# A ternary feed-forward as a pipeline of token tiles, with both ternary weight sets made inside earlier stages

## What was changed

The three matrices of the first feed-forward are loaded during `l0`, and their sums, scales, clips and ternary codes are made there, by ScalarE and GpSimd between the steps of `l0`. Stage `f0` then has tokens on partitions and runs a software pipeline: in step n it does gate and up of tile n+1, two of the butterfly passes and a transpose of tile n, the Hadamard matmuls of tile n-1 (256 columns, two per output pair, which takes in the third butterfly), and quantise, transpose, down and residual of tile n-2. The weights of the last feed-forward are loaded and coded in `m1`, transposed in 12 of its 15 tiles, stored to DRAM, and read back at the start of `f3`. At the ends of `c1`, `a2` and `a3` the layer norms of 7 of the 8 token tiles are done before the stage is over; the eighth is done at the start of the next stage. Two jobs of `c1` change their slot. In this diff the removed lines of `f0` are left out, since they stand in the kernel above.

```diff
+        def ln_tiles(e, first, last):
+            own = slice(first, last)
+            for i in range(first, last):
                 ins = e.bn_stats(st6[:, i, :], xt[:, i, :])
             dve_step(e, ins)
-            for i in range(NT):
+            for i in range(first, last):
                 ins = e.bn_aggr(mv[:, i, :], st6[:, i, :])
             dve_step(e, ins)
-            dve_step(e, e.tensor_scalar(ve[:, :], mv[:, :, 1], LN_EPS, None, ALU.add))
-            rsqrt(e, dve_step, rstd[:, :], ve[:, :], [NT])
-            for i in range(NT):
+            dve_step(e, e.tensor_scalar(ve[:, own], mv[:, own, 1], LN_EPS, None, ALU.add))
+            rsqrt(e, dve_step, rstd[:, own], ve[:, own], [last - first])
+            for i in range(first, last):
                 e.tensor_scalar(yt[:, i, :], xt[:, i, :], mv[:, i, 0:1], rstd[:, i:i + 1],
                                 ALU.subtract, ALU.mult).then_inc(y_ready, 1)
+
+        def ln_dve(e):
+            ln_tiles(e, 0, NT)
...
@@ -352,6 +364,11 @@
             e.dma_start(lnsc[:, :], a["l0_ln_scale"].unsqueeze(0).broadcast_to([P, D])).then_inc(l0_in, 16)
             e.wait_ge(trig_f, 3)
             e.dma_start(a["a3_trig"], trig[:, :, :, :]).then_inc(trig_in, 16)
+            e.wait_ge(trig_in, 80)
+            e.dma_start(f0hd[:, :], a["hadamard"]).then_inc(f0_in, 16)
+            for n, w in enumerate(("f0_gate", "f0_up")):
+                e.dma_start(f0w[:, n, :].rearrange("p (k i) -> p k i", k=KC), a[w].rearrange("(k p) i -> p k i", p=P)).then_inc(f0_in, 16)
+            e.dma_start(f0w[:, 2, :].rearrange("p (j d) -> p j d", j=FJ), a["f0_down"].rearrange("(j p) d -> p j d", p=P)).then_inc(f0_in, 16)

         L0_IN = 16 * 8

...
+                if i == 3:
+                    e.wait_ge(f0_su, 1)
+                    ins = e.matmul(ps[:, 7, 500:503], onesf[:, :], f0c[:, 0:3], start=True, stop=True, skip_group_check=True)
...
+            def f0_sum(n):
+                if n == 0:
+                    e.wait_ge(f0_in, 64)
+                e.activation(f0q[:, n, :], f0w[:, n, :], ACT.Abs, accum_out=f0c[:, n:n + 1]).then_inc(f0_r, 1)
+                if n == 2:
+                    e.wait_ge(f0_r, 3)
+                    e.sem_inc(f0_su, 1)
+
+            def f0_scaled(n):
+                e.wait_ge(f0_sc, 1)
+                e.activation(f0w[:, n, :], f0w[:, n, :], ACT.Identity, scale=f0c[:, 6 + n:7 + n], bias=f0c[:, 10:11]).then_inc(f0_r, 1)
+
+            def f0_ternary(n):
+                e.wait_ge(f0_qd, n + 1)
+                e.activation(f0q[:, n, :], f0w[:, n, :], ACT.Identity, bias=f0c[:, 11:12]).then_inc(f0_q, 1)
...
+                if i < 3:
+                    f0_sum(i)
+                if 4 <= i < 7:
+                    f0_scaled(i - 4)
+                if i >= 6:
+                    f0_ternary(i - 6)
...
+            def f0_clipped(n):
+                e.wait_ge(f0_r, 4 + n)
+                e.tensor_scalar(f0w[:, n, :], f0w[:, n, :], ROUND - 1.0, ROUND + 1.0, ALU.max, ALU.min).then_inc(f0_qd, 1)
...
+        f0w = nc.alloc_sbuf_tensor_at("f0_w", [P, 3, FJ * D], F32, offset=END - 24 * 1024)
+        f0q = nc.alloc_sbuf_tensor_at("f0_w_ternary", [P, 3, FJ * D], BF16, offset=END - 36 * 1024)
         f0x = m("f0_x_int", [P, NT, D], BF16)
         f0xT = m("f0_xT_int", [P, KC, N], BF16)
-        f0A = m("f0_inter_a", [P, FJ, N], F32)
-        f0Z = nc.alloc_sbuf_tensor_at("f0_inter_b", [P, FJ, N], F32, offset=m.at)
-        f0g = nc.alloc_sbuf_tensor_at("f0_gate", [P, 2, 512], F32, offset=m.at)
-        f0s = nc.alloc_sbuf_tensor_at("f0_silu", [P, 2, 512], F32, offset=m.at + 4096)
-        assert m.at + FJ * N * 4 <= END
-
-        m2 = Map(nc, ARENA, ARENA + 3 * FJ * D * 4)
-        f0z32 = m2("f0_z_rounding", [P, FF0], F32)
...
+        def f0_tile(n, lag):
+
+            return n - lag if 0 <= n - lag < NT else None
+        F0_STEPS = range(-1, NT + 3)
...
+            def gate_or_up(i, r):
+                if i:
+                    e.wait_ge((f0_si, f0_us)[r], i)
+                for half in range(2):
                     for kc in range(KC):
+                        at_ = kc * FF0 + half * 512
+                        ins = e.matmul(ps[:, 2 * r + half, :], f0xT[:, kc, i * P:(i + 1) * P], f0q[:, r, at_:at_ + 512],
+                                       start=(kc == 0), stop=(kc == KC - 1))
+                ins.then_inc(f0_gu, 1)
+            def inter_turned(i):
+                e.wait_ge(f0_bf, i + 1)
+                if i >= 2:
+                    e.wait_ge(f0_zt, i - 1)
+                    e.wait_ge(f0_ou, i - 1)
+                for j in range(FJ):
+                    ins = e.transpose(ps[:, 6 + j // 4, (j % 4) * P:(j % 4 + 1) * P], f0A[:, i % 2, j * P:(j + 1) * P], identf[:, :])
+                ins.then_inc(f0_tp, 1)
+            def hadamard(i):
+                e.wait_ge(f0_te, i + 1)
                 if i:
+                    e.wait_ge(f0_rd, i)
+                for j in range(FJ):
+                    c = j // 2 * 2 * P
+                    ins = e.matmul(ps[:, 4 + c // 512, c % 512:c % 512 + 2 * P], f0T[:, i % 2, j, :], f0hd[:, (j % 2) * P:(j % 2 + 2) * P],
+                                   start=(j % 2 == 0), stop=(j % 2 == 1), skip_group_check=True)
+                ins.then_inc(f0_zp, 1)
+            def z_turned(i):
+                e.wait_ge(f0_z, i + 1)
+                e.wait_ge(f0_te, min(i + 2, NT))
+                for j in range(FJ):
+                    ins = e.transpose(psb[:, 6, j * P:(j + 1) * P], f0zq[:, i % 2, j * P:(j + 1) * P], identb[:, :])
+                ins.then_inc(f0_ztp, 1)
+            def down(i):
+                if i == 0:
+                    e.wait_ge(f0_q, 3)
+                e.wait_ge(f0_zt, i + 1)
+                for j in range(FJ):
+                    ins = e.matmul(ps[:, 7, 0:D], f0zT[:, i % 2, j, :], f0q[:, 2, j * D:(j + 1) * D], start=(j == 0), stop=(j == FJ - 1))
+                ins.then_inc(f0_o, 1)
+            for n in F0_STEPS:
+                if f0_tile(n, -1) is not None:
+                    gate_or_up(n + 1, 0)
+                    gate_or_up(n + 1, 1)
+                if f0_tile(n, 1) is not None:
+                    hadamard(n - 1)
+                if f0_tile(n, 2) is not None:
+                    z_turned(n - 2)
+                    down(n - 2)
+                if f0_tile(n, 0) is not None:
+                    inter_turned(n)
             finish(e, 3, e.matmul(ps[:, 0, 0:1], identb[:, :], identb[:, 0:1], start=True, stop=True))
...
+            def silu(i):
+                e.wait_ge(f0_gu, 2 * i + 1)
+                if i == 0:
+                    e.wait_ge(f0_k, 1)
+                if i >= 2:
+                    e.wait_ge(f0_us, i - 1)
+                e.activation(f0s[:, i % 2, :], ps[:, 0:2, :].rearrange("p a b -> p (a b)"), ACT.Silu, scale=f0k[:, 0, i:i + 1]).then_inc(f0_si, 1)
+            def interT(i):
+                e.wait_ge(f0_tp, i + 1)
+                if i >= 2:
+                    e.wait_ge(f0_zp, i - 1)
+                e.activation(f0T[:, i % 2, :, :].rearrange("p j t -> p (j t)"), ps[:, 6:8, :].rearrange("p a b -> p (a b)"), ACT.Copy).then_inc(f0_te, 1)
+            def rounded(i):
+                e.wait_ge(f0_zs, i + 1)
+                if i >= 2:
+                    e.wait_ge(f0_z, i - 1)
+                e.activation(f0z32[:, i % 2, :], ps[:, 4:6, :].rearrange("p a b -> p (a b)"), ACT.Identity,
+                             scale=f0m[:, 24 + i:25 + i], bias=f0c[:, 10:11]).then_inc(f0_rd, 1)
+            def zT(i):
                 e.wait_ge(f0_ztp, i + 1)
                 if i >= 2:
                     e.wait_ge(f0_o, i - 1)
+                e.activation(f0zT[:, i % 2, :, :].rearrange("p j t -> p (j t)"), psb[:, 6, :], ACT.Copy).then_inc(f0_zt, 1)
+            for n in F0_STEPS:
+                if f0_tile(n, 2) is not None:
+                    rounded(n - 2)
+                if f0_tile(n, -1) is not None:
+                    silu(n + 1)
+                if f0_tile(n, 2) is not None:
+                    zT(n - 2)
+                if f0_tile(n, 0) is not None:
+                    interT(n)
             e.wait_ge(f0_zt, NT)
...
+            def inter(i):
+                e.wait_ge(f0_gu, 2 * i + 2)
+                e.wait_ge(f0_si, i + 1)
+                if i >= 2:
+                    e.wait_ge(f0_tp, i - 1)
+                e.scalar_tensor_tensor(f0A[:, i % 2, :], ps[:, 2:4, :].rearrange("p a b -> p (a b)"), f0c[:, 4:5], f0s[:, i % 2, :],
+                                       ALU.mult, ALU.mult).then_inc(f0_us, 1)
+            def butterflies(i):
+                e.wait_ge(f0_us, i + 1)
+                u = f0A[:, i % 2, :]
+                e.tensor_tensor(f0B[:, 0:512], u[:, 0:512], u[:, 512:1024], ALU.add)
+                dve_step(e, e.tensor_tensor(f0B[:, 512:1024], u[:, 0:512], u[:, 512:1024], ALU.subtract))
+                v, w = (t.rearrange("p (a two c) -> p a two c", a=2, two=2) for t in (f0B[:, :], u))
```

(227 more changed lines are left out.)

149 lines of the change are left out of this document (39 added, 110 removed).

## The program it belongs to

```python
def act_quant(x):                       # per token
    scale = 128 / clip(max(abs(x), axis=-1), 1e-5)
    return clip(round(x * scale), -128, 127) / scale
def weight_quant(w):                    # one scale per matrix
    scale = 1.0 / clip(mean(abs(w)), 1e-5)
    return clip(round(w * scale), -1, 1) / scale
# fwht: normalized Walsh-Hadamard transform over 1,024 channels
# first feed-forward (256 -> 1024 -> 256)
h = silu(act_quant(x) @ weight_quant(w_gate).T) * (act_quant(x) @ weight_quant(w_up).T)
y = act_quant(fwht(h)) @ weight_quant(w_down).T
# last feed-forward: w in bf16, one scale per group of 64 weights
w_hat = clip(round(w / mean(abs(w))), -1, 1) * mean(abs(w))
h = silu(gate) * up                     # gate, up = split(x @ w_gate_up_hat.T)
y = rms_norm(h) @ w_proj_hat.T
# the program
x = x + tanh(g_xattn[0]) * L0_xattn(layernorm(x), ctx)    # mLSTM
x = x + tanh(g_ffn[0])   * L0_ffn(layernorm(x))           # first ternary feed-forward
x = x + tanh(g_xattn[1]) * L1_xattn(layernorm(x), ctx)
x = x + tanh(g_ffn[1])   * L1_ffn(layernorm(x))           # 8 experts, one per token: "sorted experts"
x = x + tanh(g_xattn[2]) * L2_xattn(layernorm(x), ctx)
x = x + tanh(g_ffn[2])   * L2_ffn(layernorm(x))           # 16 experts
x = x + tanh(g_xattn[3]) * L3_xattn(layernorm(x), ctx)
x = x + tanh(g_ffn[3])   * L3_ffn(layernorm(x))           # last ternary feed-forward
```

## The kernel as it stood

| | us |
|---|---|
| median of 3 timed executions (1602.26 to 1610.63) | 1609.32 |
| the profiled execution, its own time | 1602.14 |
| its span in the trace | 1600.4 |
| TensorE busy in the span | 1206.1 |
| VectorE busy | 911.7 |
| `f0`: residual of `l0` ends, first gate matmul, butterflies start, first Hadamard matmul, last down matmul ends | 137.2, 177.2, 205.2, 240.7, 288.3 |
| `c1` to `m1`: last residual ends, transposes of the normed tokens start | 520.9, 527.4 |
| `m1`: last row scatter is issued, last expert tile is done (row gather starts) | 553.0, 654.1 |
| `a3` to `f3`: last output matmul ends, matmul loop starts, end | 1484.0, 1541.3, 1595.4 |

### One profiled run, no edit

One profiled execution on the slowest core, in us unless ns is written; L12 is line 12 of the kernel. 1 busy time (PEld: TensorE's weight loads), 2 busy tenths in 40 slices (PEclk: granted clock), 3 DMA queues, 4 the chain that ended last, 5 costly groups with the idle time before them and its releaser, 6 DMA issues.

```text
span 1600.4 us, 23218 instructions
## 1 busy us (share of the span) xinstructions
PE 1206.1 (75%) x8529; PEld 852.2 (53%) x8529; DVE 911.7 (57%) x1800; ACT 587.2 (37%) x1314; POOL 369.0 (23%) x271
## 2 busy tenths in 40 slices
PE   1582406488887299589999928999977999999166
PEld 1352106234333256488888724555556888888144
DVE  6588898566765322335444474333346756664676
ACT  2312201055555011134333212333334755653443
POOL 1222360111010100112121103444421322222013
PEclk9655759589998599799999958999988999999579
DMA  5002000700000300500000041111030000000200
GB/s 190 1 2 79 0 0 1 294 15 2 2 1 1 104 28 24 185 1 1 1 1 1 8 163 40 45 45 49 20 110 1 1 1 1 1 1 1 79 1 27
DMA packets 31730, 61.17 MB, mean 38 GB/s; under 512 B 5296, under 2 KB 23216, under 8 KB 29840
## 3 DMA queue, kind: packets, MB, share of 16 engines
q1 hardware_dynamic: 30864, 57.76, 10.1%
q0 software_dynamic: 768, 2.10, 0.4%
HBM read 53.69 MB, written 8.13 MB: 39 GB/s over the span
## 4 chain that ended last, share of the span: by engine, by line
PE 49%; DVE 22%; issue 18%; ACT 4%; POOL 4%; DMA 2%; SPq 0%; DVEq 0%; POOLq 0%; ACTq 0%
PE psum L1326 8%; PE psum L2284 4%; PE psum L1308 4%; PE psum L2256 4%; PE psum L2246 3%; PE psum L996 2%; PE psum L970 2%; PE psum L2228 2%; PE psum L2210 2%; PE psum L2608 1%; PE psum L1904 1%; PE psum L938 1%; PE psum L1876 1%; POOL a_q_rstd L2101 1%; PE psum L1003 1%
## 5 line engine op out<-in xcount | busy, mean ns | idle before, releaser
L1393 DVE TENSOR_TENSOR m_silu_up<-psum,m_silu 128x512 f32<-128x512 f32 x50 | 34.6, 692 | 133.4 <-PE psum L1326 133.4
L1166 DVE TENSOR_REDUCE c_max<-psum 128x2 f32<-128x512 f32 x128 | 85.8, 688 | 36.0 <-PE psum L970 30.6
L1062 ACT ACTIVATE c_probs<-psum 128x512 f32<-128x512 f32 x128 | 76.2, 597 | 63.0 <-PE psum L981 63.0
L1326 PE MATMUL psum<-ctxT_yT_hi,m_w_hi 128*128 128x512 bf16 x200 | 76.6, 383 | 6.8 <-DVEq L1385 6.8
L1421 POOL TENSOR_TENSOR m_h_lo<-m_h,m_h_hi 128x512 bf16<-128x512 f32 x50 | 57.8, 1157 | 82.1 <-ACT m_h_hi L1365 82.1
L1326 PE MATMUL psum<-ctxT_yT_hi,m_w_lo 128*128 128x512 bf16 x200 | 76.6, 383 | 0.0
L1326 PE MATMUL psum<-ctxT_yT_lo,m_w_hi 128*128 128x512 bf16 x200 | 76.4, 382 | 0.0
L2284 PE MATMUL psum<-a_wo,a_outT 128*128 128x256 f32 x256 | 75.1, 406 | 0.7 <-DVE x_tok L2465 0.7
L1904 PE MATMUL psum<-a_wo,a_outT 128*128 128x256 f32 x256 | 75.2, 407 | 0.0
L2002 DVE TENSOR_TENSOR a_qT<-psum,a_columns 128x512 f32<-128x512 f32 x32 | 22.0, 689 | 77.9 <-PE psum L1876 77.9
L1278 POOL TENSOR_TENSOR m_w_lo<-m_w,m_w_hi 128x768 bf16<-128x768 f32 x27 | 44.4, 1647 | 89.5 <-ACT m_w_hi L1272 89.5
(11 more groups left out here) (475 smaller groups left out, 3491.6 us busy)
## 6 DMA issues: line engine op xcount, KB each, us to landing
m_w<-m_w SPq DMA_DIRECT2D x8, 1536.0 KB, 16.7
m_w<-m_w SPq DMA_DIRECT2D x27, 384.0 KB, 3.0
a_wq<-a_wq SPq DMA_DIRECT2D x2, 2048.0 KB, 12.0
a_wo<-a_wo SPq DMA_DIRECT2D x2, 2048.0 KB, 12.4
a_trig<-trig_sin_cos SPq DMA_DIRECT2D x1, 2048.0 KB, 6.4
a_sin_cos<-a_trig SPq DMA_DIRECT2D x1, 2048.0 KB, 9.7
f_w<-f_gate_up SPq DMA_DIRECT2D x2, 1024.0 KB, 6.4
m_rows<-m_zeros SPq DMA_DIRECT2D x1, 1920.0 KB, 14.4
```

The source lines that it names most:

```text
L1062: e.activation(c1P[:, n % 8, :, :], ps[:, 2 + n % 2, :].rearrange("p (k t) -> p k t", k=2), ACT.Exp, scale=float(1.0 / np.sqrt(np.float32( ...
L1166: e.tensor_reduce(c1M[:, u % 2, j, :], ps[:, c1_score_bank(n), :].rearrange("p (q t) -> p q t", q=2), AX.X, ALU.max).then_inc(c1_mx, 1)
L1326: ins = e.matmul(ps[:, bank, :], l[:, s, o + kc * P:o + (kc + 1) * P], r[:, kc, tk], start=(x == 0), stop=(x == 3 * KC - 1))
```

## Timing with the edit

Run time went down by 4.1%.

The change made the kernel faster: 1541.93 us (median of 4, 1536.82 to 1544.92) against 1609.97 us, a ratio of 0.9585, 95% interval 0.9547 to 0.9623. The profiled execution spans 1543.1 us against 1600.4, 57.3 us less. That is not the 68.0 us between the medians, since the profiled execution of the old kernel (1602.1 us) lies at the fast end of its times and that of the changed one (1544.9 us) is the slowest of its four. The table gives the length of each stage in the two traces, from the last instruction of the stage before to its own last instruction. Among the changed kernel and the four kernels of the experiments, `c1`, `a2` and `a3`, which have the same code in all five, move by up to 5.4 us, so differences of this size in them are not read.

What follows compares the result with a forecast made beforehand. Nothing was taken to bound the program as a whole; each stage ends on its own chain, so stages were added up: -45 - 18 - 8 + 12 = -59, so 1550 us, range 1526 to 1576.

Steps and rivals of the forecast that it cites:

- Last feed-forward, forecast -45 us: Time from first weight load to first loop matmul, 56 us, falls to about 10 us: -45 us.
- Sorted experts, forecast +12 us: First block coded after the scatter, some 6 us; 48 transposes, 4 us; waits behind coding, perhaps 2: +12 us.
- Early norms, forecast -8 us, 4 at each place: Early norms at the ends of the second and third attention give 4 us each: -8 us.
- First feed-forward, forecast -18 us: Stage falls from 150 us to 130, tile loop about 112: -18 us, called the least certain term.
- The ring: Chain in each step of the first feed-forward's tile loop, matmuls to absmax and hand-offs: about 12 us.
- First attention, forecast 0 us: Work placed in the first attention fits into ScalarE's idle time; no term in the sum.
- the 22 us that the forecast took off its head: First feed-forward: of 40 us before the first gate matmul, about 18 (layer norm, token coding) are left.
- The way to slower that the forecast named: Tile loop at half clock, 18 us a step; 12 expert tiles each wait 5 us: about 1625 us; slower 0.02.

## Review

### Why the sum held, and which step of it missed

The kernel went from 1609.97 to 1541.93 us. The forecast was 59 us less. The main cause is that the ternary weights of the last feed-forward are no longer loaded, coded and transposed at the head of its stage, where the matmul loop waited for them. That stage fell from 111.0 to 62.5 us, and with that one part of the change undone the kernel took 1581.7 us, 40 us more. The second cause is the first feed-forward, 151.7 to 121.6 us, of which 18 us were lost again in the first attention. How its gain divides between the pipeline and the early weights was not measured apart.

- *Last feed-forward, forecast -45 us.* Measured -48.5. The forecast left 10 us from the end of the attention to the loop; the trace has 7 (1475.8 to 1482.8 us). The norm of one tile and the turning of the tokens run beside the load of 1.5 MB, which takes 6.51 us and ends last, so the three were not to be added. The loop behind it took 55.4 us instead of 54.1; its first matmuls ran at a granted clock (the share of TensorE's full clock that it was given) of 0.50, against 1.00 in the old kernel.
- *Sorted experts, forecast +12 us.* From the last row scatter to the row gather the changed kernel takes 110.2 us, and 99.8 with the coding taken out of the experts again. Before the first tile's matmul there are 4.3 us more (7.3 us from the last scatter to it in the old kernel, 11.6 in the new), since VectorE codes the first block only after the scatter; the 15 tiles take 4.8 us more (93.9 to 98.6), 9 us together against the old kernel. The form was right, the size a little high.
- *Early norms, forecast -8 us, 4 at each place.* The two stages give 8 us, but 6.3 at the second experts and 1.7 at the sorted experts (with the coding taken out again that stage took 145.1 us, against 146.8 in the old kernel). At both, a load of tables issued at the start of the stage now ends last (5.6 us at the second experts, 6.0 at the sorted experts). At the sorted experts the router matmul behind it took 7.0 us instead of 4.1, at a mean granted clock of 0.50 against 0.89. These two were read from traces; no run undid the norms alone.
- *First feed-forward, forecast -18 us.* Measured -30.1. Its own figures, 150 us before and 130 after, give -20. The head before the first gate matmul fell from 40 us to 19, as forecast (18). The tile loop took 102 us instead of 112. The ring, the chain of waits that one step of the loop goes through, was forecast at 12 us and came out at 11 at full clock (residual of tile 1 at 209.8 us, tile 2 at 220.8, tile 3 at 231.7), from two errors that nearly cancel: the eight Hadamard matmuls of a tile are 16 entries in the trace and took 3.45 us at full clock (forecast 8 x 0.28 = 2.2), and about half of the gate and up matmuls ran beside the ring. In the last two tiles the Hadamard group took 5.4 and 6.6 us, at a mean granted clock of 0.68 and 0.56.
- *First attention, forecast 0 us. This step was wrong: it cost 18 us.* The forecast put the added work into ScalarE's idle time and did not ask what the three clips on GpSimd do to VectorE, which carries the chain of waits at the end of this stage (the last 21 us of the old one, but for a GpSimd pass of 5.4). While they ran, three VectorE instructions took 15.8 us instead of about 1.1. With the clips on VectorE, at 1.2 us each, the first attention ended at 139.7 us instead of 155.2 and the kernel took 1525.3 us. With only ScalarE's waiting passes moved away it ended at 154.1 us, so that queue was not the cause. Why a clip on GpSimd holds VectorE up is not shown by these runs, only that it does.

That the total came near is luck: this loss of 18 us met a gain in the first feed-forward that was 12 us larger than forecast, and two terms that were 3.5 us (last feed-forward) and 2.3 us (sorted experts, 9.7 us by the stage's length) better. In the traced pair the five terms come to -58.9 us against the forecast -59, and the medians moved by 68.0. With the first feed-forward's weights put back into its own stage the kernel took 1548.9 us, with an interval that overlaps the changed kernel's, so as built their move gains little; with early weights and the clips on VectorE that stage ends 20 us earlier (261.7 us against 281.8), near the 22 us that the forecast took off its head. The way to slower that the forecast named, 18 us a step and 5 us of waiting in each of 12 expert tiles, comes to about 1656 us by its own terms and not 1625; the steps took 11 to 13 us, and 15 expert tiles together 4.8 us more.

The old kernel's trace already showed this stretching. A VectorE clip over 4,096 elements took 9.07 us beside a GpSimd clip, where the changed kernel with its clips moved to VectorE has 1.22 us for 2,048. In these lines of the old kernel's trace for the weight tile (minimum, median and maximum ns, then the first and last start) the two passes start 1 us apart:

```profile
L807 POOL TENSOR_SCALAR f_w<-f_w x1: 7942/7942/7942, 158.3 to 158.3; 128x2048 f32<-128x2048 f32 x1
L746 DVE TENSOR_SCALAR f_w<-f_w x1: 9067/9067/9067, 159.3 to 159.3; 128x4096 f32<-128x4096 f32 x1
```

### What to carry to other kernels

Weights that need coding belong where the engines that code them are idle, and the price is to be read at the place that takes them in: here 9.7 us in the sorted experts for 50 us in the last stage. Before work is given to GpSimd beside a stage that VectorE sets, look in the trace for a VectorE instruction that is far slower beside a GpSimd pass of that kind than alone. At the two expert stages, where most of the norm was taken off the head, the next wait was a small load issued at the start of the stage; issuing it earlier as well was not tried here.

### What the runs showed of the hardware

GpSimd's clip of 128 x 2048 f32 took 7.1 us and VectorE's 1.22; the second of the three on GpSimd, which began together with a VectorE `tensor_tensor` (both at 125.09 us), took 7.6. Beside a GpSimd clip, a VectorE `tensor_scalar` on 32 elements a partition took 6.47 us instead of 0.18, and two `tensor_tensor` with both inputs in SBUF took 4.47 and 4.86 us instead of 0.18 and 0.69. The first was over at 125.05 us, with its clip (125.01); the other two were over 2.5 and 2.0 us before the recorded end of theirs (130.2 against 132.7, 147.4 against 149.4); spans on GpSimd are rough. A `tensor_reduce` that had started 0.06 us before the first clip kept its 0.69 us.

Not every GpSimd pass does this. Beside GpSimd's power over 32 elements a partition, 5.45 us from 136.79 on, the `tensor_scalar` of the same line took 0.18 us, and two `tensor_tensor` with both inputs in SBUF took 0.19 and 0.69 us, their usual lengths.

The Trainium skill, page "SBUF — State Buffer", section "Who interferes with whom", describes a port pair that VectorE and GpSimd share: by it, a VectorE instruction with two SBUF inputs contends with a GpSimd instruction that reads SBUF, and a `tensor_scalar` does in a mode that uses both ports; whichever was issued first keeps the pair for the whole instruction, and on trn2 a `tensor_reduce` never contends. The three stretched instructions are of the kinds that it names; which mode the `tensor_scalar` ran in is not shown by the trace. The trace agrees with "the whole instruction" at the first clip, and by the recorded ends it does not at the other two. Beside the power pass it does not agree: two `tensor_tensor` with both inputs in SBUF were not held up, and the measurement decides.
